# An iterated factorisation on TensorE: semaphores lowered at the second product behind a wait, and a rotated loop body

**Trace summary.** The page is one execution under the profiler, slowest core; times in us unless marked ns, Lnnn a source line. Parts: engine busy times, 40 slices in busy tenths (PEclk is TensorE's granted clock), DMA queues, the critical chain, the costliest instruction groups (busy, mean ns, idle before and its releaser), DMA issues.

```text
span 219.8 us, 13281 instructions; the slowest of 8 cores (216.7 to 219.8 us)
## 1 busy us (share of the span) xinstructions
PE 199.6 (91%) x5934; PEld 169.5 (77%) x5934; DVE 145.1 (66%) x606; ACT 103.8 (47%) x359; POOL 11.3 (5%) x23
## 2 busy tenths in 40 slices
PE   7779999999889999999999999999999999999875
PEld 5446589868878888888888888888888888888643
DVE  1598767328557877667766877766766777766621
ACT  3278491260434455554444455454454445555173
POOL 4261500000000000000000000000000000000000
PEclk9699999999999999999999999999999999999999
DMA  6920000000000000000000000000000000000001
GB/s 103 286 94 3 4 0 4 0 0 3 3 3 3 1 0 0 0 0 0 0 3 0 0 0 0 0 0 1 0 0 0 0 1 0 1 0 0 0 0 36
DMA packets 1487, 3.03 MB, mean 14 GB/s; under 512 B 288, under 2 KB 800, under 8 KB 1472
## 3 DMA queue, kind: packets, MB, share of 16 engines
q1 hardware_dynamic: 1472, 2.85, 4.9%
HBM read 2.65 MB, written 0.20 MB: 13 GB/s over the span
## 4 chain that ended last, share of the span: by engine, by line
PE 74%; ACT 12%; issue 5%; DVE 4%; DMA 2%; POOL 2%; SPq 0%; DVEq 0%; POOLq 0%
PE image L1037 24%; PE image L1018 21%; PE sums L1050 9%; PE sums L873 4%; ACT ry L480 4%; ACT ry L478 3%; DVE hf L809 3%; ACT sums L486 2%; PE image L1074 2%; DMA wqkv<-in_wqkv 2%; POOL kb L350 2%; ACT sums L484 1%; PE image L1163 1%; PE sums L911 1%; PE image L1003 1%
## 5 line engine op out<-in xcount | busy, mean ns | idle before, releaser
L1018 PE MATMUL image<-hf,band 64*64 64x64 f32 x2352 | 61.9, 222 | 9.5 <-DVE hf L809 8.7
L1018 PEld LDWEIGHTS image<-hf,band 64*64 64x64 f32 x2352 | 53.2, 134 | 16.1 <-issue 12.1
L1037 PE MATMUL image<-nf,band 64*64 64x64 f32 x2400 | 58.4, 220 | 0.6 <-issue 0.6
L1037 PEld LDWEIGHTS image<-nf,band 64*64 64x64 f32 x2400 | 52.6, 135 | 2.7 <-issue 0.9
L478 ACT ACTIVATE ry<-image 128x162 f32<-128x162 f32 (+1 forms) x96 | 26.2, 273 | 47.9 <-PE image L1018 46.3
L783 DVE SCALAR_TENSOR_TENSOR rt<-image,ry 128x162 f32<-128x162 f32 (+1 forms) x96 | 26.9, 280 | 27.6 <-ACT ry L480 27.6
L1050 PE MATMUL sums<-hf,con 128*64 128x64 f32 x600 | 33.1, 232 | 0.9 <-DVE hf L802 0.2
L480 ACT ACTIVATE ry<-ry 128x162 f32<-128x162 f32 (+1 forms) x96 | 29.3, 305 | 3.0
L809 DVE SCALAR_TENSOR_TENSOR hf<-sums,hf 128x128 f32<-128x128 f32 (+1 forms) x100 | 25.2, 253 | 8.3 <-ACT sums L486 7.7
L1050 PEld LDWEIGHTS sums<-hf,con 128*64 128x64 f32 x600 | 25.1, 136 | 7.1 <-issue 0.5
L802 DVE SCALAR_TENSOR_TENSOR hf<-image,hf 128x128 f32<-128x128 f32 (+1 forms) x100 | 25.3, 253 | 6.5 <-PE image L1037 6.4
(11 more groups left out here) (181 smaller groups left out, 155.2 us busy)
## 6 DMA issues: line engine op xcount, KB each, us to landing
band<-in_band SPq DMA_DIRECT2D x1, 768.0 KB, 8.5
con<-in_con SPq DMA_DIRECT2D x1, 456.0 KB, 5.3
w<-in_w SPq DMA_DIRECT2D x1, 336.0 KB, 7.2
w<-in_w SPq DMA_DIRECT2D x1, 288.0 KB, 6.9
xw<-in_xw SPq DMA_DIRECT2D x1, 192.0 KB, 2.7
x<-in_x SPq DMA_DIRECT2D x1, 192.0 KB, 5.7
out<-out_t SPq DMA_DIRECT2D x2, 96.0 KB, 1.8
vec<-in_vec SPq DMA_DIRECT2D x1, 160.5 KB, 2.7
```

What stands on the lines that cost most here:

```text
L1018: mm = nc.tensor.matmul(outer(out, dy, dx), band[rows, 1, c, n], square(hf[rows, j, c]), start=(n == 0), stop=(n == len(NEAR) - 1), skip_g ...
L1037: mm = nc.tensor.matmul(square(out), band[rows, 0, q, n], outer(nf[rows, j, q], dy, dx), start=(n == 0), stop=(n == len(NEAR) - 1), skip_g ...
```

**Timings so far.**

| what | value |
|---|---|
| time, median of 3 runs | 224.59 us (223.07 to 234.0) |
| the profiled execution: its time, its span | 221.62 us, 219.8 us |
| TensorE busy (PE) | 199.6 us, 91% of the span |
| VectorE (DVE), ScalarE (ACT) busy | 145.1 us, 103.8 us |
| chain that ended last, by engine | PE 74%, ACT 12%, issue 5%, DVE 4% |
| one turn of TensorE's loop | 6.14 us (from 103.22 to 109.36 us), 24 turns |
| idle of PE before L1018, put down to DVE L809 | 8.7 us in 23 times, longest 0.4 us |
| granted TensorE clock, 50 to 190 us | 1.00 of full |

**Computes.**

```python
def nnmf_conv(x, w):                       # 6 groups of 16 channels, 3x3 window
    wp = jnp.abs(w)
    wp = wp / jnp.maximum(wp.sum(axis=(1, 2, 3), keepdims=True), EPS)
    wt = transpose_kernel(wp, HEADS)
    x = x / jnp.maximum(x.sum(axis=1, keepdims=True), EPS)
    h = jnp.full((x.shape[0], cout, x.shape[2], x.shape[3]), 1.0 / cout, x.dtype)

    def step(h, _):
        recon = conv2d(h, wt, HEADS)
        nu = x / jnp.maximum(recon, EPS)
        h = h * conv2d(nu, wp, HEADS)
        h = h / jnp.maximum(h.sum(axis=1, keepdims=True), EPS)
        return (h, None)
    h, _ = lax.scan(step, h, None, length=25)
    return h
```

**Change tried.** It does two things. The decrement of each semaphore that TensorE waits for moves from the first to the second product behind the wait; where the second product already carries another increment (the sums of image 0's part of two), it moves on to the third product of `correlate(1, 1)`. And the loop body begins at `reconstruct(1, 1)` instead of `reconstruct(0, 0)`: the order of the products is the same, one turn is written out (its head before the loop, its tail behind it), the loop has 23 turns, and its backward branch stands in front of `reconstruct(1, 1)`.

```diff
@@ reconstruction
-                        if taken and n == k == 0:
+                        if taken and n == 0 and k == 1:
                             mm.then_inc(S[taken], -1)
@@ correlate
-            def correlate(j, part):
+            def correlate(j, part, summed=None):
...
-                        if n == k == 0:
+                        if n == 0 and k == 1:
                             mm.then_inc(S["nu_" + tag], -1)
+                        if summed and n == 1 and k == 0:
+                            mm.then_inc(S[summed], -1)
                 mm.then_inc(S["cv_" + tag], 1)
@@ factor_sums
-                        if half == 0 and c == chunks[0]:
+                        if half == 1 and c == chunks[0] and not (last and c == chunks[-1]):
                             mm.then_inc(S["hp_" + tag], -1)
@@ the loop
                 correlate(0, 1)
                 factor_sums(0, 0, True, False)
                 factor_sums(0, 1, False, True)
-                correlate(1, 1)
+                correlate(1, 1, summed="hp_two0")
                 correlate(1, 0)
 
-            correlations_and_sums()
-            with pe.Fori(0, ITERS - 1):
-                reconstruct(0, 0)
+            def sums_of_image_1():
                 factor_sums(1, 1, True, False)
                 factor_sums(1, 0, False, True)
+
+            def next_reconstruction():
+                reconstruct(0, 0)
+                sums_of_image_1()
                 reconstruct(0, 1)
+
+            correlations_and_sums()
+            next_reconstruction()
+            with pe.Fori(0, ITERS - 2):
                 reconstruct(1, 1)
                 reconstruct(1, 0)
                 correlations_and_sums()
-            factor_sums(1, 1, True, False)
-            factor_sums(1, 0, False, True)
+                next_reconstruction()
+            reconstruct(1, 1)
+            reconstruct(1, 0)
+            correlations_and_sums()
+            sums_of_image_1()
```

**Predicted.** The prediction took the factorisation's 24 turns of 6.14 us, a chain over TensorE, ScalarE and VectorE, to set the time. From 223.7 us it subtracted 3.4 (branch) and 0.5 (decrements): 219.8 us, range 216.3 to 223.2 us.

**After the run.** Faster: a run takes 4.9% less time than it did.

The changed kernel takes 212.84 us (median of 4 runs, 212.47 to 213.05) against 224.12 us before (median of 4): a ratio of 0.951, 95% interval 0.9465 to 0.9554. One of the four executions before took 234.0 us in the slower state of the chip, in which cores show a lower granted clock, and the ratio leaves it out (the other three took 223.07 to 224.59 us, median 223.65 us).

What follows compares the result with a forecast made beforehand.

Steps and rivals of the forecast that it cites:

- the chain and the branch: Factorisation loop: the backward branch before reconstruct(0, 0) delays each turn 0.14 us; moved into idling, 3.4 us less.
- the term for the decrements: Factorisation's remaining batch borders: moved decrements save an estimated 0.02 us a turn, 0.5 us, and remove no instruction.
- The feared way to slower: Branch's new place: delays the product behind by 0.2 us a turn, about 225.5 us; slower by over 2%: 0.03.

**Why the prediction was wrong.**

It named the right direction and one of two causes, and put the larger one at almost nothing.

**What held: the chain and the branch.** The prediction said that everything up to the reconstruction of image 0's first part delays every turn, that the loop's backward branch stood on this path and cost 0.14 us there, and that it would vanish in TensorE's idle time. With the rotated loop alone the turn went from 6.14 to 6.00 us, and the distance from image 1's correlation to that reconstruction from 1.17 to 1.03 us: 0.14 us, as read off the one place of the trace before where TensorE passes that border without a branch. 24 x 0.14 = 3.4 us was forecast (TensorE jumps back only 23 times, so 3.2 us). From the first `reconstruct(0, 0)` to the last the kernel before took 142.3 us (median of the eight cores) and this one 138.9 us: 3.4 us less. The kernel measured 219.31 us against 224.06 us, ratio 0.9805 (0.9734 to 0.9875).

**What failed: the term for the decrements.** The prediction gave the moved decrements 0.02 us a turn, 0.5 us in all, and said that they remove no instruction. The 0.02 us was an estimate that no row carried; only a larger cost at the sums was allowed for in words. With them alone the turn fell by 0.25 us, to 5.89 us, and the kernel measured 216.49 us against 224.06 us, ratio 0.9668 (0.9594 to 0.9742). This is the main cause of the measured outcome: from the first `reconstruct(0, 0)` to the last, the median core took 142.3 us before and 133.0 us after; with the decrements alone it took 135.6 us, 6.7 of the 9.3 us. As long as a batch's first product took down the semaphore that the batch waited for, the wait was compiled into an instruction of its own on TensorE's sequencer, ahead of the weight load; once the decrement stood on the second product, the wait went onto the weight load. TensorE's trace has 322 separate semaphore instructions before and 26 after, and the page has 13281 and 12983 instructions. The cost shows best at the wait that ends TensorE's idle time: 0.14 us from VectorE's end to TensorE's first product before, 0.04 us after.

**Is it the separate wait, or the decrement on the first product?** The wait. With the decrements left on the second product and an always satisfied semaphore put on the weight load, so that the real wait had to be separate, the kernel took 221.83 us, ratio 0.9941 (0.9901 to 0.9981) to the kernel before, again with 0.14 us behind VectorE. A turn was 5.99 us on one core and 6.13 us on the seven others, where a pause at the loop's head came on top (see below). With the two swapped, the satisfied wait separate and the real one on the weight load, a turn was 5.78 us and the time 212.87 us, as the changed kernel. Both have the same number of instructions, 13259. So neither the count of instructions nor the decrement's place costs by itself. What costs is a real wait that TensorE's sequencer has to pass as an instruction of its own, where the semaphore comes late or the sequencer has no lead. The Trainium skill, "Advanced Engine Details and Errata", section "Sequencer Loop", has two ways for an instruction: engine instructions are pushed into a queue and wait there for their semaphores, while a control instruction is executed by the sequencer itself. If the separate wait is such a control instruction, the traces here agree with it: on the weight load the wait left 0.04 us behind VectorE, as an instruction of its own 0.14 us. That the one is the reason of the other is argued and not shown.

**How the misreading came about.** The prediction judged the decrement at one border, from image 1's reconstruction to image 0's correlation, where the next batch starts before the last record of the one ahead ends. The change does leave that border as it was, 0.95 us before and after. But it is one where the sequencer runs ahead: the separate wait there has its record at 103.89 us, 0.28 us before the batch starts, and VectorE had written the operand by 103.74 us. The borders where the semaphore comes late, or where the branch has used up the sequencer's lead, are those that paid: 0.08 us at image 0's sums, 0.10 us at the reconstruction behind the branch, 0.08 us behind VectorE, together, with rounding, the 0.25 us. And the row that could have told it was on the chain of the kernel before: 0.14 us of "issue" between VectorE and TensorE, beside 0.02 us between ScalarE and VectorE. "Issue" is time in which the engine waited for nothing that the profile shows; it was left out of the sum.

**The first turn.** Another part is outside the steady turns. The kernel before stalls once where it first runs through its loop's code; the timeline of TensorE there:

```profile
57.59 0.68 PE L1018 MATMUL image<-hf,band 64*64 64x64 f32 x14
59.00 1.21 PE L1018 MATMUL image<-hf,band 64*64 64x64 f32 x48 [0.73 <-issue]
```

and of the changed kernel:

```profile
58.70 0.68 PE L1018 MATMUL image<-hf,band 64*64 64x64 f32 x16
59.67 1.15 PE L1018 MATMUL image<-hf,band 64*64 64x64 f32 x48 [0.30 <-DVE hf L809]
```

From the first `reconstruct(0, 0)` to the second it took 7.65 us on this core before (6.84 to 7.65 us over the cores) and 5.82 us after (at most 6.33 us). With the rotated loop alone it still took 6.6 to 7.4 us, with the decrements alone at most 5.94 us. With the decrements moved and the real waits split off again it was 6.26 to 6.90 us, with satisfied ones split off instead 5.82 to 5.84 us. So this gain comes with the separate real waits too. What the sequencer waited for there stays open.

**The sum.** From the first `reconstruct(0, 0)` to the last, 23 turns by 0.363 us make 8.3 us, and the stall in the first turn 1.5 us more, together 9.9 us: 142.84 us on the slowest core of the profiled execution before, 132.97 us after. In these two executions the time differs by 221.62 - 212.47 = 9.2 us, since the part ahead of the factorisation ended later after the change (54.84 for 53.49 us). Without the one execution of 234.0 us the medians differ by 223.65 - 212.84 = 10.8 us; the timed executions before lie 1.4 to 3.0 us above their profiled one. No row shows these 1.6 us. The granted clock is a candidate: the slowest core had a mean of 0.992 in the profiled execution before, and 0.962 to 0.977 in five of seven other executions of that kernel. What a lower clock can cost was seen on a core of the kernel with one decrement put back, where 6.8 us at 1.2 GHz behind the factorisation (TensorE had been busy for 2.59 of the 4.20 us ahead of it) came with 3.1 us more than on a core at full clock.

**The feared way to slower** was that the branch delays the product behind it even at its new place, by 0.2 us a turn, for which there was no row (and from 223.7 us the sum 1.4 us more gives 225.1 us, not the 225.5 us stated). In the changed kernel it doesn't: the branch ends 0.65 us before the product starts. But a delay at that place can occur: with one decrement put back in front of just that batch, the separate wait cost its 0.08 us a turn and with it came a pause of 0.216 us behind the third weight load of the loop, of which 0.14 us ended up in the turn (6.006 for 5.866 us). That kernel took 219.55 us; with its code shifted by three idle products ahead of the factorisation the pause was gone, a turn was 5.84 us and the time 215.42 us. Whether the branch has a part in the pause stays open.

**What to carry to other kernels.**

On TensorE, look at whether the first product behind a wait takes down the same semaphore: here that turned the wait into a separate instruction of the sequencer, and where the semaphore came late or the sequencer had no lead this cost 0.08 to 0.10 us each time. An increment of another semaphore on such a product did no harm in these traces. Put the decrement on a later product, and if two waits are needed, see that the one that comes last is the one on the weight load. Price the "issue" pieces of a chain like busy time, compare the same hand-over between other engines, and compare the instruction count of the page before and after; a loop's backward branch belongs where the engine idles anyway.

**What the runs showed of the hardware.**

- A separate wait of TensorE's sequencer has a record of 51 ns, and the next weight load comes 76 ns behind its start. If the semaphore is already up and the sequencer has a lead it costs nothing (212.87 us with 12 of them a turn).
- The loop's compare-and-branch on TensorE's sequencer has a record of 208 ns. Where no idle time hid it, it cost 0.14 us of the turn in front of a separate wait, and 0.11 us where the wait sat on the weight load. The Trainium skill, "Advanced Engine Details and Errata", section "Control Flow Timing", puts a compare-and-branch at about 108 ns; the record here is twice that, and the measurement decides.
- The same loop took 219.55 or 215.42 us with its code shifted by three products that have nothing to do with it: a pause of 0.216 us behind the loop's third weight load came and went. It appeared only with a separate wait at the loop's head, and not with every one: the rotated loop alone has such a wait and no pause (36 ns to the fourth weight load). Why the place of the code matters stays open.
- A wait sat on the weight load of a product that carried an increment of another semaphore, and became an instruction of its own where the product took down the waited-for semaphore (322 such instructions before, 26 after).
